# Second routing in two batches, bf16 row tables, rows numbered by partition, last sums on VectorE, and seven more unread products

## Chip, cores and metric

The kernel runs on one core of a Trainium2 chip. The metric is the device time of one execution in microseconds, the median of several runs. A profiled execution lies beside them; all rows below come from that one execution, in microseconds from the start of its span.

## What is computed

Four layers over x of 32 x 64 x 128 (2048 tokens of 128 features), each added to x: a spectral quaternion attention, a mixture of 8 experts with one shared expert (all computed for every token and weighted), a softmax attention with 16 heads over a context, and a second mixture of 8 experts of which each token uses its best two. The last layer is the one that matters most here:

```python
x = x + _L0_xattn_ref(_layernorm(x), ctx, ...)
x = x + _L0_ffn_ref(_layernorm(x), ...)
x = x + _L1_xattn_ref(_layernorm(x), ctx, ctx, mask, ...)
x = x + _L1_ffn_ref(_layernorm(x), router_w, w1, w2)

def _L1_ffn_ref(x, router_w, w1, w2):
    logits = jnp.einsum('nc,ec->ne', xf, router_w)
    probs = jax.nn.softmax(logits, axis=-1)
    top_w, top_i = jax.lax.top_k(probs, TOP_K)          # TOP_K = 2 of 8
    top_w = top_w / jnp.sum(top_w, axis=-1, keepdims=True)
    comb = jnp.einsum('nk,nke->ne', top_w, jax.nn.one_hot(top_i, E))
    h = jax.nn.gelu(jnp.einsum('nc,ech->enh', xf, w1), approximate=False)
    y = jnp.einsum('enh,ehc->enc', h, w2)
    out = jnp.einsum('ne,enc->nc', comb, y)
```

## The kernel before

The program is written engine by engine: SP (SyncE) issues the plain DMAs, GpSimd (POOL) some element work and the indirect DMAs, ScalarE (ACT) copies and activations, VectorE (DVE) element work and reductions, TensorE (PE) products. Each engine runs its list in the order in which it is written, and semaphores order the engines against one another. The 2048 tokens are NT = 16 tiles of P = 128, in NG = 4 groups of GT = 4 tiles; token t*128+p lies in lane p of tile t. `norm_stats(r, g)` and `norm_apply(r, g)` (DVE, L776 and L789) are layer norm r of group g; POOL computes the reciprocal root between them (L543, L545).

Start. POOL clears a block of zeros (L482), the value table V2 of the second attention (L483) and smaller things before its first root. ACT fills `shared` (L625), then copies each of the 16 spectral tiles out of PSUM (`copy_spec`, and the copy at L637). TensorE transforms and projects tile by tile (`transform`, `project`); the first projection also needs DVE's split of the biases (L815 to L832). POOL's fill of V2 with ones (L548) follows its first root. V2 is first needed by `copy_values(0)`.

Second attention. NS = 32 half tiles go through scores, softmax, turned probabilities, values, turned heads and output products, each stage one or two steps behind the other (PE's loop at L1465 with six steps more than NS to drain it). `keep_busy` (L1424) issues full products whose result nothing reads, at the steps listed in KEEP_AT: one product of 128x128 by 128x512 each at n = 2, 3, 5 and 6. DVE's `attend` (L1019) reduces, subtracts, scales the heads, adds the outputs to X (`add_heads`, L1009), and at its last steps does the statistics and normalisations of layer norm 3 (`early_norms`).

Second routing. TensorE turns the normalised groups (`turn_group(2, g)`), ACT copies them to xT, and `logits(1, 2, g)` multiplies them with the router's weights into one bank, group g-1 behind the turn of group g (L1492 to L1496). When all 16 tiles are there, DVE takes the differences to the maximum (`logit_differences`, L909), ACT the exponential (L622), and `route` (L917) finds the two best experts and their shares, in some 16 dependent steps over all 16 tiles.

Row tables. From L1084 to L1145 DVE and two products on TensorE give each of the 2 x 2048 (token, expert) pairs a place in ET = 39 tiles of 128 rows, one expert per tile. To turn places into row numbers, DVE builds `one_hi` (f32, which of the 39 tiles) and `one_lo` (bf16, which of the 128 lanes); POOL multiplies `one_hi` with `tile_s` (L583), DVE multiplies it with `nth_s` (L1128); 64 products of `one_lo` and `row_hi` add up, in `rows_b`, the row number of each place. A place's number is 128 times the tile of its token plus the lane; pairs of the second choice lie 2048 further on.

Expert stage. SP has stored the normalised rows to `normed` in memory, row t*128+p (L465). POOL fetches the rows of eight tiles ahead with indirect DMAs (L579), and then alternates: one fetch, one scatter of a finished tile to `expert_out` (L593). TensorE turns a tile and does two layers of four products; ACT copies the turned tile and applies Gelu (L757, with a table load before the first); DVE copies the expert's weights together (L1151) and the outputs out of PSUM (L1164).

Tail. When all scatters have landed, SP reads `expert_out` back into Y, eight DMAs (L472). For each group DVE adds the first choice times its share (L1169), ACT multiplies the second choice with its share (L761), POOL adds the two (L599), and SP stores the group (L476).

## Time and profile before

| | us |
|---|---|
| median of three runs | 414.31 (413.11 to 415.25) |
| profiled execution | 413.9 |
| its span | 412.1 |

Busy in the span: PE 327.1 us (79%), DVE 229.2 (56%), ACT 172.0 (42%), POOL 146.7 (36%). A busy time is a mean over stages with different limits: in each stage one asks what ends last there. The page cuts the span into 40 slices of about 10.3 us and gives busy tenths, and PEclk, the granted clock of TensorE in tenths. A timeline gives start, duration, engine, line, operation and names; "x4" are four instructions run together, whose duration is from the first's start to the last's end. A bracket at the end says how long the engine was idle before it and what released it. The durations of neighbours can overlap by a little, since each contains its own start and finish.

### The profile page before, as it was taken

Reading aid. Unit: us, or ns where it says so; the run is one execution under the profiler, and the core shown is the slowest. Engines: PE = TensorE matmul, PEld = TensorE weight load, DVE = VectorE, ACT = ScalarE, POOL = GpSimd, SP = SyncE. Lnnn points to the kernel's source line nnn. Section 1 sums busy time; section 2 is a strip of 40 time slices with the busy share of each in tenths; the row PEclk is TensorE's granted clock in tenths of the full one; section 3 lists DMA queues with packets and bytes.
Section 4 is the critical chain, followed back from the end, with each engine's and each line's share of the span. In section 5 each row is a group of like instructions: output and inputs, shape, how many; then the busy total and the mean of one; then the engine's idle time right before and its main releaser. Section 6 shows DMA issues by size and latency. Waiting matters only on the chain.

```text
span 412.1 us, 8062 instructions
## 1 busy us (share of the span) xinstructions
PE 327.1 (79%) x2723; PEld 242.7 (59%) x2723; DVE 229.2 (56%) x683; ACT 172.0 (42%) x343; POOL 146.7 (36%) x174
## 2 busy tenths in 40 slices
PE   0998989889999999999999996612699787887500
PEld 0756557457666676664666665602699777776500
DVE  2728699497845424286777778388143333323132
ACT  8242323532474454446677772100344332332231
POOL 9111120110635422312000004002777777777622
PEclk9999999999999999999999998555599999999955
DMA  7910000000132333466334001100111112112182
GB/s 215 373 19 2 0 0 2 1 2 0 40 77 49 87 97 91 163 222 192 98 97 121 12 2 52 51 1 2 45 53 45 49 49 51 46 49 44 37 228 77
DMA packets 31785, 29.25 MB, mean 71 GB/s; under 512 B 4961, under 2 KB 27687, under 8 KB 31362
## 3 DMA queue, kind: packets, MB, share of 16 engines
q1 hardware_dynamic: 29250, 24.08, 19.8%
q0 software_dynamic: 2496, 4.66, 4.2%
q8 instruction: 23, 0.38, 0.4%
q14 instruction: 16, 0.13, 0.1%
HBM read 21.38 MB, written 7.80 MB: 71 GB/s over the span
## 4 chain that ended last, share of the span: by engine, by line
PE 29%; issue 9%; POOL 8%; DVE 7%; DMA 4%; ACT 1%; SPq 1%; POOLq 0%; ACTq 0%; DVEq 0%
PE bank L1176 20%; POOL arena L579 6%; PE bank L1433 5%; POOL expert_out L593 2%; PE bank L1451 2%; DMA expert_out<-arena,to_i 2%; DMA arena<-normed,from_i 1%; DMA shared<-expert_out 1%; PE bank L1285 1%; DVE shared L1130 1%; DVE shared L1128 1%; SPq L472 1%; PE bank L1457 1%; PE bank L1517 0%; DVE X L1169 0%
## 5 line engine op out<-in xcount | busy, mean ns | idle before, releaser
L605 ACT ACTIVATE arena<-bank 128x128 f32<-128x128 f32 (+1 forms) x71 | 23.1, 352 | 91.1 <-PE bank L1517 61.1
L543 POOL TENSOR_SCALAR veps<-mv 128x4 f32<-128x4 f32 x16 | 4.0, 250 | 147.9 <-DVE mv L786 147.8
L579 POOL DMA_INDIRECT arena<-normed,from_i x39 | 38.4, 986 | 19.8 <-issue 11.0
L593 POOL DMA_INDIRECT expert_out<-arena,to_i x39 | 39.5, 1013 | 12.3 <-issue 11.1
L1176 PE MATMUL bank<-arena 128*128 128x128 f32 x312 | 43.1, 283 | 0.0
L1176 PE MATMUL bank<-w_s,arena 128*128 x312 | 41.8, 278 | 0.0
L1176 PEld LDWEIGHTS bank<-arena 128*128 128x128 f32 x312 | 39.5, 198 | 0.0
L1176 PE MATMUL bank<-W,spec 128*128 128x128 f32 (+1 forms) x128 | 37.8, 439 | 1.8 <-ACT arena L605 1.8
L1176 PEld LDWEIGHTS bank<-w_s,arena 128*128 128x128 f32 x312 | 38.6, 195 | 0.1
L1164 DVE COPY arena<-bank 128x128 f32<-128x128 f32 x39 | 11.4, 292 | 48.7 <-DMA expert_out<-arena,to_i 32.1
L1176 PE MATMUL bank<-xT,up_s 128*128 128x512 f32 x72 | 37.7, 605 | 0.0
L757 ACT ACTIVATE arena<-bank 128x512 f32<-128x512 f32 x39 | 23.3, 597 | 24.8 <-PE bank L1176 24.7
L1151 DVE COPY arena<-w_s 128x512 f32 x39 | 20.9, 536 | 19.3 <-issue 16.1
L605 ACT ACTIVATE Ct<-bank 128x128 f32<-128x128 f32 (+1 forms) x80 | 28.2, 403 | 6.2 <-PE bank L1457 4.3
L1176 PEld LDWEIGHTS bank<-down_s,w_s 128*128 128x128 f32 x192 | 24.8, 191 | 7.6 <-issue 5.5
L727 ACT ACTIVATE qkv<-spec 128x512 f32<-128x512 f32 x32 | 20.2, 631 | 18.9 <-DVE spec L1038 18.9
L1517 PE MATMUL bank<-id_s,arena 128*128 128x128 f32 x39 | 12.4, 318 | 19.3 <-DMA arena<-normed,from_i 17.9
L1176 PEld LDWEIGHTS bank<-W,spec 128*128 128x128 f32 x128 | 19.5, 195 | 11.3 <-issue 10.5
L1176 PE MATMUL bank<-down_s,w_s 128*128 128x128 f32 x192 | 25.8, 277 | 0.4 <-DVE w_s L964 0.4
L1025 DVE TENSOR_REDUCE smax<-bank 128x8 f32<-128x512 f32 x32 | 21.8, 682 | 4.5 <-PE bank L1176 4.4
L685 ACT ACTIVATE w_s<-bank,upb_s 128x512 f32<-128x512 f32 x24 | 16.5, 687 | 17.3 <-PE bank L1176 17.2
L964 DVE TENSOR_TENSOR w_s<-w_s,bank 128x512 f32<-128x512 f32 x20 | 13.4, 678 | 16.4 <-ACT w_s L685 16.3
(199 smaller groups left out, 633.4 us busy)
## 6 DMA issues: line engine op xcount, KB each, us to landing
w_s<-in_w SPq DMA_DIRECT2D x2, 1024.0 KB, 5.8
shared<-expert_out SPq DMA_DIRECT2D x8, 256.0 KB, 5.1
stack<-w_s SPq DMA_DIRECT2D x8, 192.0 KB, 2.8
shared<-stack SPq DMA_DIRECT2D x16, 96.0 KB
stack<-arena SPq DMA_DIRECT2D x8, 192.0 KB, 4.2
arena<-stack SPq DMA_DIRECT2D x16, 96.0 KB
w_s<-in_w SPq DMA_DIRECT2D x2, 768.0 KB, 8.2
X<-in_x_t SPq DMA_DIRECT2D x4, 256.0 KB, 7.2
```

The source lines that it names most:

```text
L579: nc.gpsimd.indirect_dma_start(ex[:, i % NX], None, normed[:, :], bass.IndirectOffsetOnAxis(ap=from_i[:, i:i + 1], axis=0)).then_inc(ex_lo ...
L593: nc.gpsimd.indirect_dma_start(expert_out[:, :], bass.IndirectOffsetOnAxis(ap=to_i[:, i:i + 1], axis=0), ey[:, i % 4], None, bounds_check= ...
L605: return nc.scalar.activation(dst, src, ACT.Copy)
L685: nc.scalar.activation(hid_at(i), up_b[i % 2][:, :], ACT.Silu, bias=upb0_s[:, e:e + 1]).then_inc(hid_ready, 1)
L727: nc.scalar.activation(prb[:, n % 2, :], sdif[:, n % 2].rearrange("p a k -> p (a k)"), ACT.Exp, scale=-SCALE).then_inc(prb_ready, 1)
L757: nc.scalar.activation(ehT[:, i % 2], eup_b[i % 2][:, :], ACT.Gelu).then_inc(eh_ready, 1)
L964: nc.vector.tensor_tensor(hid_at(i), hid_at(i), spread_b[k % 2][:, :], ALU.mult).then_inc(scaled_ready, 1)
L1025: step(nc.vector.tensor_reduce(smax[:, n % 2, :], sv, AX.X, ALU.max))
L1151: nc.vector.tensor_copy(w1_now[:, i % NW], w1_s[:, expert, :, :].rearrange("p k h -> p (k h)")).then_inc(w1_taken, 1)
L1176: return nc.tensor.matmul(dst, lhsT, rhs, start=start, stop=stop, **kw)
L1433: last = nc.tensor.transpose(prbT_b[n % 2][:, j * P:(j + 1) * P], prb[:, n % 2, j * P:(j + 1) * P], id_s[:, :])
L1517: nc.tensor.transpose(ext_b[i % 2][:, 0:P], ex[:, i % NX], id_s[:, :]).then_inc(exT_ready, 1)
```

## The change

- V2 is cleared by ACT, in four copies of zeros behind the tiles 4 to 7, instead of by POOL at its start; POOL's fill with ones moves behind the root of layer norm 1, group 2.
- ACT runs one Silu on a single column before the first layer of experts and one Gelu before the second, so that each table is loaded there.
- KEEP_AT has one product each at n = 33 to 36 more, and three follow the 64 row products; `keep_busy` reads `up0_s` instead of CT.
- TensorE turns groups 0 and 1, then does their logits, then turn and logits of group 2, then of group 3; the last group's logits go to another bank. DVE and ACT route 12 tiles first and then 4.
- `one_hi` is bf16 and 40 wide (EW), as is `row_hi`; DVE's multiplication is split in two halves, since `nth_s` has a column for each choice.
- A token's row in `normed` and `expert_out` is lane*16 + tile: each lane's four tiles of a group are 2 KB in a row. `tile_s` and `nth_s` hold the numbers for that.
- DVE does the last sums, behind its four products of each group; POOL does none.

```diff
-KEEP_AT = {2: 1, 3: 1, 5: 1, 6: 1}
+EW = ET + 1
+KEEP_AT = {2: 1, 3: 1, 5: 1, 6: 1, 33: 1, 34: 1, 35: 1, 36: 1}
...
-        nth_s = sb("nth_s", [P, 1])
+        nth_s = sb("nth_s", [P, TOP])
...
-        one_hi = shared[:, NC * P // 2:NC * (P // 2 + ET)].rearrange("p (n k) -> p n k", n=NC)
+        one_hi = shared[:, NC * P // 2:NC * (P + EW) // 2].bitcast(BF16).rearrange("p (n k) -> p n k", n=NC)
...
+        last_logit_b = bank[2]
...
-                sp.dma_start(normed[g * GC:(g + 1) * GC, :].rearrange("(t p) d -> p t d", p=P),
+                sp.dma_start(normed[:, :].rearrange("(p t) d -> p t d", p=P)[:, g * GT:(g + 1) * GT, :],
                              xn_at(3, g)).then_inc(normed_stored, 16)
...
-                    at = c * TOK + g * GC
-                    sp.dma_start(Y[:, c, g * GT:(g + 1) * GT, :],
-                                 expert_out[at:at + GC, :].rearrange("(t p) d -> p t d", p=P)).then_inc(Y_loaded[g], 16)
+                    rows = expert_out[c * TOK:(c + 1) * TOK, :].rearrange("(p t) d -> p t d", p=P)
+                    sp.dma_start(Y[:, c, g * GT:(g + 1) * GT, :], rows[:, g * GT:(g + 1) * GT, :]).then_inc(Y_loaded[g], 16)
...
-            nc.gpsimd.memset(V2[:, :, :, :], 0.0).then_inc(v2_ready, 1)
...
+            nc.gpsimd.memset(table_s[:, :], 0.0).then_inc(nil_ready, 1)
...
-                if NORMS[n] == (0, 0):
+                if NORMS[n] == (1, 2):
+                    pool.wait_ge(v2_zeroed, 4)
                     for r in range(2):
                         nc.gpsimd.memset(V2[64 * r:64 * r + 64, :, :, PC + r:PC + r + 1], 1.0).then_inc(v2_ready, 1)
...
-            nc.gpsimd.tensor_tensor(row_hi[:, :, 0], one_hi, tile_s[:, :].unsqueeze(2).to_broadcast([P, NC, ET]),
+            nc.gpsimd.tensor_tensor(row_hi[:, :, 0], one_hi, tile_s[:, :].unsqueeze(2).to_broadcast([P, NC, EW]),
...
-            for g in range(NG):
-                v, y = (a.rearrange("p t d -> p (t d)") for a in (X[:, g * GT:(g + 1) * GT, :], Y[:, 1, g * GT:(g + 1) * GT, :]))
-                pool.wait_ge(x_first, g + 1)
-                pool.wait_ge(y_second, g + 1)
-                nc.gpsimd.tensor_tensor(v, v, y, ALU.add).then_inc(x_done, 1)
...
+                if 4 <= j < 8:
+                    b = 8 * (j - 4)
+                    copy(V2[:, b:b + 8, :, :].rearrange("p b h c -> p b (h c)"),
+                         zeros[:, 0:HP * VC].unsqueeze(1).to_broadcast([P, 8, HP * VC])).then_inc(v2_zeroed, 1)
...
+            act.wait_ge(nil_ready, 2)
+            nc.scalar.activation(table_s[:, 2:3], table_s[:, 0:1], ACT.Silu)
             copy_shares(0)
...
-            exp_logits(2, 0, NT)
+            exp_logits(2, 0, NT - GT)
+            exp_logits(3, NT - GT, NT)
+            nc.scalar.activation(table_s[:, 1:2], table_s[:, 0:1], ACT.Gelu)
...
-            logit_differences(2, 1, 0, NT)
-            route(2, 0.0, 0, NT)
+            for k, lo, hi in ((2, 0, NT - GT), (3, NT - GT, NT)):
+                logit_differences(k, 1, lo, hi)
+                route(k, 0.0, lo, hi)
...
-            tt(one_hi, row(ord_s[:, 0:ET], NC), col(spot_hi[:, :], ET), ALU.is_equal).then_inc(one_hi_ready, 1)
+            tt(one_hi, row(ord_s[:, 0:EW], NC), col(spot_hi[:, :], EW), ALU.is_equal).then_inc(one_hi_ready, 1)
             dve.wait_ge(one_hi_ready, 1)
-            ts(row_hi[:, :, 1], one_hi, nth_s[:, 0:1], None, ALU.mult).then_inc(row_hi_ready, 1)
+            ts(row_hi[:, 0:NT, 1], one_hi[:, 0:NT], nth_s[:, 0:1], None, ALU.mult)
+            ts(row_hi[:, NT:NC, 1], one_hi[:, NT:NC], nth_s[:, 1:2], None, ALU.mult).then_inc(row_hi_ready, 1)
...
                 last.then_inc(x_first, 1)
+                dve.wait_ge(x_first, g + 1)
+                dve.wait_ge(y_second, g + 1)
+                v, y = (a.rearrange("p t d -> p (t d)") for a in (X[:, g * GT:(g + 1) * GT, :], Y[:, 1, g * GT:(g + 1) * GT, :]))
+                tt(v, v, y, ALU.add).then_inc(x_done, 1)
...
-                    last = mm(logit_b[f][:, j * NE:(j + 1) * NE], xT[:, j * P:(j + 1) * P], gate_s[f][:, :])
-                if g == NG - 1 or (f == 0 and g == HG - 1):
+                    last = mm((last_logit_b if (f, g) == (1, 3) else logit_b[f])[:, j * NE:(j + 1) * NE], xT[:, j * P:(j + 1) * P], gate_s[f][:, :])
+                if g == NG - 1 or g == (NG - 2 if f else HG - 1):
                     last.then_inc(logits_ready[f], 1)
...
-                    mm(dst, id_s[:, :], CT[:, 0:dst.shape[1]])
+                    mm(dst, id_s[:, :], up0_s[:, 0:GT, :].rearrange("p e d -> p (e d)"))
...
-            for g in range(NG):
+            turn_group(2, 0)
+            turn_group(2, 1)
+            logits(1, 2, 0)
+            logits(1, 2, 1)
+            for g in range(2, NG):
                 turn_group(2, g)
-                if g >= 1:
-                    logits(1, 2, g - 1)
-            logits(1, 2, NG - 1)
+                logits(1, 2, g)
...
             last.then_inc(rows_ready, 1)
+            keep_busy(bank[5][:, :], 3)
...
-        "tile_rows": np.tile(np.arange(0, TOP * TOK, P, dtype=np.float32), (P, 1)),
-        "nth": np.arange(1, P + 1, dtype=np.float32)[:, None], "tile_starts": np.tile(np.arange(0, TOK, P, dtype=np.float32), (P, 1)),
+        "tile_rows": np.tile(np.arange(1, NT + 1, dtype=np.float32), (P, TOP)),
+        "nth": np.arange(0, TOK, NT, dtype=np.float32)[:, None] + np.array([0, TOK], np.float32), "tile_starts": np.tile(np.arange(0, TOK, P, dtype=np.float32), (P, 1)),
```

## Rows read from the trace of the kernel before

**Rows 1.** The page's part 2, 40 slices of 10.3 us, busy tenths

```profile
ACT  8242323532474454446677772100344332332231
...
POOL 9111120110635422312000004002777777777622
```

**Rows 2.** Timeline of the start: start us, duration us, engine, line, operation, names

```profile
1.17 3.94 POOL L483 MEMSET V<- 128x4608 f32 x1
...
5.70 0.38 DVE L786 BATCH_NORM_AGGREGATE mv<-stats 128x2 f32<-128x6 f32 x4
...
8.98 1.26 DVE L800 TENSOR_SCALAR xn<-X,mv,rstd 128x128 f32<-128x128 f32 x4 [2.90 <-POOL rstd L545]
...
15.07 0.22 DVE L832 CAST dcb<-dcs 96x128 bf16<-96x128 f32 x1
...
16.35 0.44 PE L1176 MATMUL bank<-bsplit,dcb 96*128 96x128 bf16 x2
```

**Rows 3.** Timeline of ScalarE, select's copy and the first Silu's load

```profile
27.86 1.07 ACT L605 ACTIVATE bres<-sel_s 96x1024 bf16<-96x1024 f32 x1
...
79.49 1.28 ACT L685 ACT_TABLE_LOAD   x1 [0.37 <-PE bank L1176]
```

**Rows 4.** Busy time by stretch: PE, PEld, DVE, ACT, POOL, then PEclk, DMA, GB/s

```profile
248.70:253.70 5.00, 1.98 (x10) 1.27 (x10) 4.44 (x24) 0.83 (x3) 1.68 (x3) 0.98 0.15 44
...
254.00:264.00 10.00, 10.00 (x49) 9.70 (x47) 4.40 (x23) 2.39 (x4) 2.63 (x4) 0.50 0.26 79
```

**Rows 5.** The chain that ended last, 185 to 193 us: an unread product

```profile
191.31 0.87 PE bank L1176 x2
```

**Rows 6.** Timeline, the last normalisation, the last turn, the last eight logit tiles

```profile
257.92 1.12 DVE L800 TENSOR_SCALAR CT<-X,mv,rstd 128x128 f32<-128x128 f32 x4 [0.49 <-POOL rstd L545]
...
259.96 1.09 PE L1285 MATMUL bank<-id_s,CT 128*128 128x128 f32 x4
...
260.85 3.42 PE L1176 MATMUL bank<-gate_s,xT 128*128 128x8 f32 x16
```

**Rows 7.** Timeline of VectorE, sum and last product of two routings (eight, sixteen tiles)

```profile
72.67 0.22 DVE L930 TENSOR_REDUCE lsum<-lexp 128x8 f32<-128x64 f32 x1
...
75.97 0.22 DVE L956 TENSOR_TENSOR comb<-prob,above 128x64 f32<-128x64 f32 x1
...
265.30 0.29 DVE L930 TENSOR_REDUCE lsum<-lexp 128x16 f32<-128x128 f32 x1 [0.38 <-ACT lexp L622]
...
269.92 0.29 DVE L956 TENSOR_TENSOR comb<-prob,above 128x128 f32<-128x128 f32 x1
```

**Rows 8.** Timeline, the two row table products

```profile
278.16 2.99 DVE L1128 TENSOR_SCALAR shared<-shared,nth_s 128x1248 bf16<-128x1248 f32 x1
...
278.20 2.29 POOL L583 TENSOR_TENSOR shared<-shared,tile_s 128x1248 bf16<-128x1248 f32 x1 [20.39 <-DVE shared L1126]
```

**Rows 9.** Timeline of GpSimd, its first and last scatter

```profile
299.42 1.02 POOL L593 DMA_INDIRECT expert_out<-arena,to_i  x1 [0.70 <-issue]
...
389.53 0.98 POOL L593 DMA_INDIRECT expert_out<-arena,to_i  x1 [0.30 <-issue]
```

**Rows 10.** Timeline of the tail

```profile
395.49 1.14 DVE L1169 SCALAR_TENSOR_TENSOR X<-shared,share,X 128x128 f32<-128x128 f32 x4 [7.43 <-DMA shared<-expert_out]
...
400.18 3.87 DVE L1169 SCALAR_TENSOR_TENSOR X<-shared,share,X 128x128 f32<-128x128 f32 x8 [0.66 <-DMA shared<-expert_out]
...
401.86 1.28 ACT L761 ACTIVATE shared<-shared,share 128x128 f32<-128x128 f32 x4 [0.40 <-DMA shared<-expert_out]
...
404.13 1.26 POOL L599 TENSOR_TENSOR X<-X,shared 128x512 f32<-128x512 f32 x1 [0.75 <-DVE X L1169]
```

**Rows 11.** DMA queue: packets, MB, share of 16 engines; 391.8 to 401.9, 403 to 412.1

```profile
q1 hardware_dynamic: 4364, 2.36, 83.9%
...
q1 hardware_dynamic: 288, 0.52, 15.3%
```

**Rows 12.** One line's durations, ns min/median/max: a sum of 128x512 on VectorE

```profile
L846 DVE TENSOR_TENSOR arena<-arena x8: 677/692/693, 30.6 to 93.7; 128x512 f32<-128x512 f32 x8
```

## What I expected before the run

> **What bounds the kernel now.** I read the page's slices first [rows 1]: GpSimd (POOL), idle or nearly so for most of the span, is at seven tenths in every slice from 28 to 36. So there are regions with different limits: a start, a long middle up to about 248 us that the change leaves alone, and a last third made of a serial chain on VectorE (DVE), a stage paced by POOL, and a tail. I read the start and the last third in the timeline.
>
> At the start DVE's first normalisation stands idle for 2.90 us until POOL has the reciprocal root, and POOL is late because it first clears V2 for 3.94 us [rows 2]. From 254 to 264 us TensorE works without a gap at a granted clock of 0.50 of full speed, 1.2 GHz instead of 2.4 [rows 4]; it had been at 2.4 GHz while it was 40% busy (1.98 of 5.00 us). DVE waits there for the last logits, which end at 264.27, 5.2 us after its own last normalisation [rows 6]. Then routing and tables run on DVE. POOL issues 78 indirect transfers, first eight fetches and then 70 that take turns: from 299.42 to 389.53 these are (389.53-299.42)/70 = 1.287 us each, of which 0.30 is gap [rows 9]. That is a pure POOL bound. The tail runs from 391.8 on, where the expert outputs are read back [rows 11], to POOL's last sum at 404.13+1.26 = 405.39 [rows 10].
>
> **Start: V2 cleared by ScalarE (ACT).** POOL's fills follow one another, so without those 3.94 us they are all done when DVE's statistics end, at 5.70+0.38 = 6.08. The root's two steps took about 1.4 us, up to 8.98-0.1; they can start at 6.2 now, so DVE goes on at 7.7 instead of 8.98: 1.3 us earlier. The first projection then meets the next limit: its bias product started at 16.35 and needs DVE's cast ending at 15.07+0.22 = 15.29, whose chain began right behind the normalisation at 8.98+1.26 = 10.24 and needs loads of its own, which no row shows landing earlier [rows 2]. If that chain doesn't move, 16.35-15.29 = 1.06 is left. I take 1.0; bounds 0.5 (half of it) and 1.3. ACT pays four copies of 1152 elements a lane. The nearest row, 1024 elements, took 1.07 us [rows 3], so 1.2 us each, in ACT's gaps between the tiles 4 to 7: the slices there (3 and 4) show ACT two to three tenths busy [rows 1]. I cost it at nothing; without that cover it is 4 x 1.2 = 4.8. The fill with ones moves behind POOL's seventh root, in slice 8, where POOL is busy one tenth and then idle for a slice [rows 1]; its new wait for ACT's clears is long over by then: nothing.
>
> **Table loads ahead of need.** The Silu load of 1.28 us came while ACT had just waited for TensorE [rows 3]. Loaded earlier it gives between 0 and 1.28; I take 0, because the copy of shares now queues behind it and gets about 1 us later. The Gelu load moves out of the first expert tile. It is worth 0 as long as POOL paces that stage.
>
> **Four unread products at the end of the attention.** One such product cost 0.87 us at full clock [rows 5]; four are 3.5 us, put into the 5.00 us in which TensorE was idle for 5.00-1.98 = 3.02 [rows 4]. Each stands ahead of a turn or an output product for which DVE waits, so not all of the idle time can be used. DVE was 4.44 of 5.00 us busy, so the first two delays fall into DVE's own work, while the last two push the last two head sums. I take 0.65 us on the path (bounds 0 and 3.5). In return the clock should stay at 2.4 GHz up to the last logits. At half clock a group of four turns took about 1.1 and a group of logits 3.42/2 = 1.71 [rows 6]; at full clock I use half, 0.55 and 0.86.
>
> **Second routing in two batches.** Working forward: the last normalisation ended at 257.92+1.12 = 259.04 and ends at 259.7 now. Turn, copy (0.6) and logits of group 2 follow the third one (258.1), in TensorE's new order, so the first twelve tiles are ready at 258.1+0.55+0.7+0.9 = 260.3, after DVE is free. Duration of a routing: from its sum to its last product, 16 tiles took 269.92+0.29-265.30 = 4.91, eight took 75.97+0.22-72.67 = 3.52 [rows 7], so 0.174 a tile and 2.13 fixed. With the difference and exponential before it (from the logits' end at 264.27 to 265.30 for 16; my estimate for eight, by the same slope, is 0.85) a batch costs 2.9+0.19n: 5.2 for twelve, 3.65 for four, 8.8 together where one took 5.9. The split adds 2.9 us to DVE's chain. It ends at 260.4+8.8 = 269.2, before 269.92+0.29 = 270.2: 1.0 us gained, of which I keep 0.9. The split pays only if its first batch starts before 270.2-8.8 = 261.4. With the faster clock alone one batch would end near 262.0+5.9 = 267.9, so I count the split as a loss of some 1.3 inside a gain. Bounds for this whole part: -2.4 (first rival) and 1.1.
>
> **bf16 row tables.** The scaling on DVE took 2.99 us beside POOL's 2.29, and ended (278.16+2.99 = 281.15) 0.66 after POOL's end at 278.20+2.29 = 280.49 [rows 8]: DVE stood still while POOL ran. Its two bf16 halves can at best shorten the 0.66, to about 0.45. The four comparisons behind it then start about 0.2 earlier, less a little for rows of 40 instead of 39: 0.1 us. The upper bound is the whole 2.4 of standing still. The Trainium skill (SBUF — State Buffer, Who interferes with whom) says that such pairs hold a shared port exclusively, and that a DVE instruction with two SBUF inputs also waits for a GpSimd instruction that reads SBUF; by that the comparisons would wait for POOL even if the two halves went first, and the sum would be the same 0.1. The trace agrees: in the tail DVE's eight fused products beside POOL's sum took 3.87 us, four without it 1.14 [rows 10].
>
> **Three products after the row products.** At half clock 3 x 1.74 = 5.2 us from about 286.5 to 291.7. The next thing on TensorE is the turn of the first fetched tile, which has to be issued and land first. If they overrun, POOL's eight issues before 299.42 (some 10 us) cover it. In return the first expert tile runs at full clock, and POOL's idle 0.70 before its first scatter becomes the usual 0.30 [rows 9]: 0.4 (bounds 0 and 0.7).
>
> **Rows numbered by partition, last sums on DVE.** Reading back was limited by the transfers: 4364 packets in 10.1 us at 83.9% of 16 engines are 10100 x 0.839 x 16 / 4364 = 31 ns for mostly 512 bytes; the final stores, 288 packets in 9.1 us at 15.3%, cost 77 ns for mostly 2 KB [rows 11]. Now 2 MB are 1024 packets of 2 KB: 1024 x 77/16 = 4.9 us instead of 4096 x 31/16 = 7.9. If the transfers begin about 1.3 after 391.8, the four groups land near 394.7, 396.0, 397.3 and 398.6; the last had landed just before ACT's products at 401.86 [rows 10]. DVE then sets the end: a group is four products in 1.14 (ACT takes 1.28 for its four [rows 10]), a settling of 0.1 and a sum of 0.69 (nearest row [rows 12], the same shape on DVE), 1.92 in all, the first 2.1 because it waits for ACT's four products. Behind that wait stand the next group's products, and SP's store waits for the sum. End: 394.7+2.1+3 x 1.92 = 402.6 against 405.39: 2.8 us (bounds 1.2, third rival, and 3.1). The stores of the normalised rows get the same packets; they follow the normalisations that end at 259 and are read 30 us later: nothing.
>
> **Sum.** 1.0+0.9+0.1+0.4+2.8 = 5.2. The profiled execution took 413.9 (span 412.1 and 1.8 around it), 0.4 below the median of 414.31 and inside 413.11 to 415.25. 413.9-5.2 = 408.7.
>
> **Rivals.**
> 1. The clock falls all the same. For: TensorE was 40% busy before it fell, and the copies between turn and logits still leave it idle. Against: the products fill most of the 3.02 us. Then turns and logits keep 1.1 and 1.71, the first batch starts at about 263.8 and the second ends at 263.8+8.8 = 272.6, 2.4 later than before. Time: 408.7+3.3 = 412.0.
> 2. The bf16 halves and the comparisons get past POOL: 2.3 more, 406.4. Against: the two rows that ended in step with POOL.
> 3. The longer rows bring nothing: the groups land as before (third 400.18, fourth 401.86 [rows 10]), and DVE ends at 400.18+2.1+1.92 = 404.2, a gain of 1.2. Time: 408.7+1.6 = 410.3. Against: 31 and 77 ns per packet. Beside it stands the Trainium skill (DMA: Bandwidth & Descriptors, Specifications), which puts the smallest transfer for line rate at 512 bytes; by that, reading back is already at its rate.
> 4. Slower: an indirect issue gets dearer, as its 128 rows now lie 16 rows and more apart. The place is POOL's stage of 78 issues; from 5.2/78 = 0.067 us each it eats all gains. At 0.1 it is 7.8 us: 416.5. Against: the pitch was 1.287 over 70 issues whatever rows they named [rows 9], and transfers hide behind eight buffers.
>
> **How the numbers follow.** Forecast 0.60, rivals 0.12, 0.10, 0.13, 0.05. The forecast's own bounds (0.5 to 1.3, 0 to 1.1, 0 to 0.3, 0 to 0.7, 2.3 to 3.1) give 407.4 to 411.1. To hold 8 in 10 the range takes in rivals 2 and 3 and reaches rival 1: 406.0 to 412.0. A measurement here can tell about 0.5% (2 us) from no change; faster by more, under 411.8, holds the forecast, rivals 2 and 3 and a little of rival 1: 0.85; within it 0.10; slower 0.05.
>
> **What would show it.** Right: DVE's first normalisation near 7.7; granted clock 1.00 from 254 to 260; two chains of routing of about 5.2 and 3.65 that end near 268 (1.0 earlier by the start); the scaling still ending with POOL; a pitch of 1.287 in POOL's stage; Y landing within 5.5 us, and DVE's last sum 12 us after the read-back began. Wrong: a clock of 0.50 at the logits, halves that end before POOL, another pitch.

## The result and the profile after

The changed kernel takes 407.69 us (median of four runs, 407.12 to 408.76), the kernel before, run beside it, 414.07 us: a ratio of 0.985 (95% interval 0.981 to 0.988). The forecast was 408.7. The profiled execution after took 407.57 us with a span of 405.8; before it was 413.9 with 412.1. So 6.3 us of span are gone, against the 5.2 of the sum, but they did not go where the sum had put them.

The span can be cut at five instructions that both kernels have. Each number is the difference of two starts or ends in the two timelines; the first, for instance, is the start of the last normalisation, 257.92 in [rows 6] and 257.19 below:

| stretch | before | after | gained |
|---|---|---|---|
| start to last normalisation | 257.92 | 257.19 | 0.73 |
| last normalisation to first fetch | 30.78 | 31.26 | -0.48 |
| first fetch to last scatter | 100.83 | 100.35 | 0.48 |
| last scatter to first load of expert outputs | 2.26 | 2.26 | 0 |
| first load to end of the last sum | 13.60 | 11.99 | 1.61 |
| last sum to end of the span | 6.71 | 2.75 | 3.96 |

The first fetch and the first load of the kernel before, then the first fetch of the changed kernel (its first load stands with the tail below):

```profile
288.70 1.24 POOL L579 DMA_INDIRECT arena<-normed,from_i  x1 [8.20 <-DVEq L1145]
...
391.79 5.58 SPq L472 DMA_DIRECT2D shared<-expert_out  x8
```

```profile
288.45 1.24 POOL L582 DMA_INDIRECT arena<-normed,from_i  x1 [8.02 <-DVEq L1152]
```

The largest line of the table is one that the prediction has no term for, and the routing, which should have gained, lost. The lines of the profile after that answer to those of before follow, stage by stage.

Start, timeline of the changed kernel (start, duration, engine, line, operation, idle time before and its releaser), to be read against [rows 2]:

```profile
7.47 1.12 DVE L805 TENSOR_SCALAR xn<-X,mv,rstd 128x128 f32<-128x128 f32 x4 [1.58 <-POOL rstd L547]
9.99 0.73 DVE L820 TENSOR_SCALAR W<-W 128x64 f32<-128x64 f32 x6 [1.41 <-DMA dcs<-in_dcsel]
...
15.07 0.24 PEld L1187 LDWEIGHTS bank<-bsplit,dcb 96*128 96x128 bf16 x2 [0.52 <-DVE dcb L837]
15.22 0.44 PE L1187 MATMUL bank<-bsplit,dcb 96*128 96x128 bf16 x2
```

The first normalisation starts 1.5 us earlier, then DVE waits 1.41 us for a load. TensorE's load of weights now waits 0.52 us for DVE's last cast, and the bias product is 1.13 us earlier.

The end of the second half, timelines of TensorE, ScalarE and VectorE of the changed kernel; before it was [rows 6, 7]:

```profile
254.54 1.97 PE L1187 MATMUL bank<-gate_s,xT 128*128 128x8 f32 x16 [0.34 <-ACT xT L602]
256.76 1.12 PE L1296 MATMUL bank<-id_s,CT 128*128 128x128 f32 x4 [0.25 <-DVE CT L805]
258.65 1.85 PE L1187 MATMUL bank<-gate_s,xT 128*128 128x8 f32 x8 [0.78 <-ACT xT L602]
260.36 1.09 PE L1296 MATMUL bank<-id_s,CT 128*128 128x128 f32 x4
262.23 1.85 PE L1187 MATMUL bank<-gate_s,xT 128*128 128x8 f32 x8 [0.78 <-ACT xT L602]
...
261.49 0.60 ACT L602 ACTIVATE xT<-bank 128x512 f32<-128x512 f32 x1 [2.98 <-PE bank L1296]
261.98 0.27 ACT L619 ACTIVATE lexp<-ldif 128x96 f32<-128x96 f32 x1
...
257.19 1.12 DVE L805 TENSOR_SCALAR CT<-X,mv,rstd 128x128 f32<-128x128 f32 x4 [0.49 <-POOL rstd L547]
260.54 0.26 DVE L917 TENSOR_REDUCE lmax<-bank 128x12 f32<-128x96 f32 x1 [2.23 <-PE bank L1187]
260.83 0.26 DVE L919 TENSOR_TENSOR ldif<-bank,lmax 128x96 f32<-128x96 f32 x1
262.29 0.25 DVE L935 TENSOR_REDUCE lsum<-lexp 128x12 f32<-128x96 f32 x1 [1.20 <-ACT lexp L619]
266.53 0.19 DVE L917 TENSOR_REDUCE lmax<-bank 128x4 f32<-128x32 f32 x1
269.89 0.19 DVE L961 TENSOR_TENSOR comb<-prob,above 128x32 f32<-128x32 f32 x1
```

The first logit group of eight tiles (16 records) takes 1.97 us, the third and the fourth, of four tiles each, 1.85: these two run at half the clock. Busy time by stretch of the changed kernel (columns as in [rows 4]) shows where the granted clock fell from 1.00 to 0.50:

```profile
255.00:256.00 1.00, 1.00 (x12) 1.00 (x11) 0.91 (x7) 0.00 (x0) 0.78 (x3) 1.00 0.00 0
256.00:257.00 1.00, 0.75 (x6) 0.66 (x6) 0.70 (x3) 0.00 (x0) 1.00 (x1) 0.64 0.00 0
257.00:258.00 1.00, 0.88 (x4) 0.47 (x3) 0.81 (x4) 0.09 (x1) 0.09 (x1) 0.50 0.46 174
```

In the kernel before it was at 0.50 throughout 254 to 264 [rows 4]; here it falls about 256.5. Another wait is new: the first batch's differences end at 261.09, but their exponential starts at 261.98, because it stands behind the last turn's copy (261.49) in ScalarE's list, and that copy waits for the last turn. DVE stands idle for 1.20 us. The weights are done at 270.08, against 270.21 before.

Row tables of the changed kernel (DVE, then POOL), to be read against [rows 8]:

```profile
278.05 2.56 DVE L1134 TENSOR_SCALAR shared<-shared,nth_s 128x640 bf16<-128x640 bf16 x1
280.54 0.37 DVE L1135 TENSOR_SCALAR shared<-shared,nth_s 128x640 bf16<-128x640 bf16 x1
...
278.09 2.34 POOL L586 TENSOR_TENSOR shared<-shared,tile_s 128x1280 bf16<-128x1280 bf16 x1 [21.01 <-DVE shared L1132]
```

Of two halves with the same number of elements, the one beside POOL takes 2.56 us and the other 0.37. The second ends at 280.91, 0.48 after POOL. First and last scatter, to be read against [rows 9]:

```profile
298.78 1.02 POOL L596 DMA_INDIRECT expert_out<-arena,to_i  x1 [0.31 <-issue]
...
388.80 0.98 POOL L596 DMA_INDIRECT expert_out<-arena,to_i  x1 [0.30 <-issue]
```

The tail of the changed kernel (SP's queue, then DVE), to be read against [rows 10], and the first DMA queue from the first load to 401.2 us (packets, MB, share of 16 engines), against [rows 11]:

```profile
391.06 3.95 SPq L476 DMA_DIRECT2D shared<-expert_out  x8
...
395.64 1.14 DVE L1176 SCALAR_TENSOR_TENSOR X<-shared,share,X 128x128 f32<-128x128 f32 x4 [8.31 <-DMA shared<-expert_out]
397.02 0.69 DVE L1181 TENSOR_TENSOR X<-X,shared 128x512 f32<-128x512 f32 x1 [0.24 <-ACT shared L766]
...
402.36 0.69 DVE L1181 TENSOR_TENSOR X<-X,shared 128x512 f32<-128x512 f32 x1
...
q1 hardware_dynamic: 1440, 2.62, 79.7%
```

The packets are a third as many, and yet the first group starts 4.58 us after the first load is issued, not 3.70 (395.49-391.79) as before. From there DVE goes through the four groups almost without a pause, and its last sum ends at 403.05; POOL's ended at 405.39.

### The profile page after: what moved, and what is told of

It is laid out like the page before. It is cut to its first block, busy times and chain, and to the rows that moved or that the text cites. A ratio compares the mean times of both kernels' runs of the same rounds, so it can differ in the third digit from the quotient of the medians.

```text
span 405.8 us, 8114 instructions
## 1 busy us (share of the span) xinstructions
PE 331.4 (82%) x2737; PEld 241.0 (59%) x2737; DVE 232.1 (57%) x704; ACT 176.3 (43%) x350; POOL 137.6 (34%) x170
## 4 chain that ended last, share of the span: by engine, by line
PE 26%; DVE 10%; issue 9%; POOL 8%; DMA 5%; ACT 1%; POOLq 0%; SPq 0%; DVEq 0%; ACTq 0%
PE bank L1187 18%; POOL arena L582 6%; PE bank L1444 5%; POOL expert_out L596 2%; DMA expert_out<-arena,to_i 2%; PE bank L1462 2%; DMA arena<-normed,from_i 2%; DVE shared L1137 1%; DMA shared<-expert_out 1%; PE bank L1296 1%; DVE X L1176 1%; DVE X L1181 1%; DVE shared L1134 1%; DVE stats L788 1%; DVE CT L805 0%
## 5 line engine op out<-in xcount | busy, mean ns | idle before, releaser
L1187 PE MATMUL bank<-arena 128*128 128x128 f32 x312 | 41.5, 276 | 0.0
L1187 PEld LDWEIGHTS bank<-arena 128*128 128x128 f32 x312 | 37.8, 191 | 0.0
L1531 PE MATMUL bank<-id_s,arena 128*128 128x128 f32 x39 | 12.1, 311 | 15.9 <-DMA arena<-normed,from_i 15.3
```

The costliest lines, as they stand in the source:

```text
L1187: return nc.tensor.matmul(dst, lhsT, rhs, start=start, stop=stop, **kw)
L1531: nc.tensor.transpose(ext_b[i % 2][:, 0:P], ex[:, i % NX], id_s[:, :]).then_inc(exT_ready, 1)
```

## The experiments

All runs but the third start from the changed kernel. The edits are shown shortened. Ratios are to the kernel before, run beside each on the same chip; that of the changed kernel is 0.985 (0.981 to 0.988). Beside the twelve runs the kernel before took 413.94, 414.87 or 415.17 us, so differences of a microsecond between runs are better read from the ratios than from the times.

### Who ends the program: three runs

The 3.96 us gained behind the last sum needed a cause. The first run puts the last sums back on POOL, the second leaves them on DVE and gives POOL one tiny fill behind them, the third takes the kernel before and moves the sums alone.

```
# 1: the sums on GpSimd again
-  dve: tt(v, v, y, ALU.add).then_inc(x_done, 1)
+  pool: nc.gpsimd.tensor_tensor(v, v, y, ALU.add).then_inc(x_done, 1)
# 2: one fill on GpSimd, last
+  pool.wait_ge(x_done, NG)
+  nc.gpsimd.memset(table_s[:, 0:1], 0.0)
# 3: the kernel before, with
-  pool: nc.gpsimd.tensor_tensor(v, v, y, ALU.add).then_inc(x_done, 1)
+  dve: tt(v, v, y, ALU.add).then_inc(x_done, 1)
```

> The changed kernel with one part undone: the last sums are back on GpSimd. In the traces the span ended 6.7 us after GpSimd's last sum before the change (405.39 to 412.1) and 2.75 us after VectorE's last sum in the changed kernel (403.05 to 405.8), although the final store lands 2.3 us after its issue in both. Theory A (GpSimd needs some 6 us after its last instruction before the program can end, and the change hides that): the last sum ends about 1 to 2 us later than 403.05 and the span ends 6.7 us after it, near 411; the time is 5 to 6 us over that of the changed kernel. Theory B (only the sums themselves got shorter): the span ends 2.75 us after the last sum, near 407.

> The changed kernel, sums on VectorE, with one tiny fill added on GpSimd that waits for the last sum. Nothing waits for the fill. Theory A (GpSimd's end of program starts after its last instruction and takes some 6 us): the span ends about 6.5 us after the fill, near 409.8, 4 us later than without it. Theory B (GpSimd's sums were slow, its end is free): no change, 405.8 within 0.3.

> The kernel before with only the last sums moved to VectorE. By my prediction's step the sums alone give 1.2 us (VectorE ends at 404.2 instead of 405.39). Theory A: 1.2 plus some 4 us, because the span then ends with the store's landing, 2.75 us after the last sum: about 407 for the span, 5.2 us less than before. Theory B: 1.2 us less, span near 411.

Measured, in this order: 413.52 us (ratio to before 1.000, 0.998 to 1.002), 411.92 us (0.9945, 0.992 to 0.997) and 409.13 us (0.990, 0.987 to 0.993). POOL's last instruction in the first run and the last ones of both engines in the second, from their timelines:

```profile
403.80 1.26 POOL L602 TENSOR_TENSOR X<-X,shared 128x512 f32<-128x512 f32 x1 [0.75 <-DVE X L1181]
```

```profile
403.94 0.10 POOL L599 MEMSET table_s<- 128x1 f32 x1 [14.00 <-DVE X L1183]
...
403.18 0.69 DVE L1183 TENSOR_TENSOR X<-X,shared 128x512 f32<-128x512 f32 x1
```

The spans are 411.7 and 410.7. From the end of POOL's last instruction to the end of the span it is 411.7-405.06 = 6.64 and 410.7-404.04 = 6.66; in the kernel before, 412.1-405.39 = 6.71. Where POOL had ended with the last scatter (389.78 in the changed kernel) the span ends 2.7 us after DVE's last sum: 2.75 there, 406.1-403.40 = 2.70 in the third run. A fill of 0.10 us, for which no work waits, gave back 4.2 of the changed kernel's 6.4 us of gain (411.92 against 407.69). The last store is not what ends the span there: in the kernel before it is issued at 405.4 and lands 2.3 us later, at 407.7, while the span goes on to 412.1; in the changed kernel it lands at 405.4 in a span of 405.8. Theory A holds: the cost hangs on how late POOL does its last work and not on the sums; what passes in those 6.65 us no row shows. As an estimate from these figures, POOL's last instruction would be free in the changed kernel if it ended by 405.8-6.65, about 399 us. Moving the sums alone brought 4.8 us (413.94 to 409.13), and the whole change without that move 0.4, which is no difference: in the total, the move is all of the gain that stands clear of the noise. (The profile of the third run is of an execution of 407.95 us, below its median, and shows 6.0 us of gain in the span.)

### Rows numbered by partition

```
-  sp.dma_start(Y[:, c, g*GT:(g+1)*GT, :], rows[:, g*GT:(g+1)*GT, :])             # 2 KB runs
+  sp.dma_start(Y[:, c, g*GT:(g+1)*GT, :],
+               expert_out[at:at + GC, :].rearrange("(t p) d -> p t d", p=P))     # 512-byte runs
   # likewise the store of the normalised rows and the constants of the row tables
```

> The changed kernel with the rows of the two buffers in memory numbered by tile again, 512 bytes at a time. If the 2 KB rows shorten the read-back as I predicted (groups landing 1.3 us apart instead of 1.9), the last sum comes 1.2 to 1.6 us later than in the changed kernel. If they bring nothing, because VectorE's 1.78 us a group sets the pace and the first group lands as late as before, it comes within 0.4 us. GpSimd's pitch of 1.286 us stays in both cases.

407.54 us (0.985, 0.982 to 0.988), the same as with 2 KB. The tail of this run, SP's queue and DVE:

```profile
390.89 5.70 SPq L476 DMA_DIRECT2D shared<-expert_out  x8
...
394.59 1.14 DVE L1177 SCALAR_TENSOR_TENSOR X<-shared,share,X 128x128 f32<-128x128 f32 x4 [7.43 <-DMA shared<-expert_out]
...
397.41 1.14 DVE L1177 SCALAR_TENSOR_TENSOR X<-shared,share,X 128x128 f32<-128x128 f32 x4 [0.74 <-DMA shared<-expert_out]
...
402.34 0.69 DVE L1182 TENSOR_TENSOR X<-X,shared 128x512 f32<-128x512 f32 x1
```

With small pieces the first group comes 3.70 us after the first load, as before the change, and the second group is waited for (0.74); with large ones the first comes at 4.58 and nothing is waited for later. Both end some 12 us after the load (12.14 and 11.99), at the pace of DVE, which starts a group every 1.78 us. By the prediction's page of the Trainium skill (DMA: Bandwidth & Descriptors, Specifications) 512 bytes already have line rate; the trace agrees as far as the end of the tail goes, and no further, since DVE sets that end.

### One batch again

```
-  for k, lo, hi in ((2, 0, NT - GT), (3, NT - GT, NT)):
-      logit_differences(k, 1, lo, hi); route(k, 0.0, lo, hi)
+  logit_differences(2, 1, 0, NT); route(2, 0.0, 0, NT)        # one exponential, one bank of logits
```

> The changed kernel with its second routing in one batch over 16 tiles again, the logits of all groups in one bank and one exponential; the rest as after. Theory S (the split earned almost nothing as it stands: the first batch gains a start 3.5 us earlier, but its exponential stands behind the last turn's copy in ScalarE's list, 0.8 us, and the split's second batch adds its own 3.55 us): one batch begins at the last logit's end, about 264.2 us, takes the 5.9 us that the single batch took before, and the weights are done at 270.1 against 270.08 with two batches; total 407.7, within 0.4 of after. Rival T (the split saves what it was costed at, 2.9 us plus 0.19 us for each of the 12 tiles taken ahead, less the wait): the weights are done 1.3 us later, 271.4, and the total is 409.0.

408.17 us (0.985, 0.982 to 0.987). From the start of the last normalisation to the end of the weights it takes 270.44-257.62 = 12.82 us, with two batches 270.08-257.19 = 12.89. In both profiles the clock had fallen by the third turn, which took 1.11 and 1.12 us, so the two compare. As the change stands, the split earns nothing.

### Without the four products

```
-  KEEP_AT = {2: 1, 3: 1, 5: 1, 6: 1, 33: 1, 34: 1, 35: 1, 36: 1}
+  KEEP_AT = {2: 1, 3: 1, 5: 1, 6: 1}
```

> The changed kernel without its four unread products ahead of the last turns (around 247.6 to 252.3 us); the three others and the rest as after. Theory C (the products kept the granted clock at full until the first eight logit tiles were done, and no longer): the clock falls near 253.4 us as in the kernel before, the first logits and turns up to 256.5 us run at the lower level and take 1 to 1.9 us longer on TensorE, of which the norms on VectorE hide most, since the last turn waits for the last norm; the last norm ends 0.2 us earlier, the routing's weights are done between 0.2 us earlier and 0.4 later: total 407.5 to 408.1. Rival D (the clock of the first logits sets the routing's start): the weights are done 0.9 us later or more, total 408.6 or above.

410.38 us (0.990, 0.987 to 0.993): rival D, though this interval and that of the changed kernel overlap by 0.001, so that the stage has to decide. Busy time by stretch (as above) and TensorE's timeline of this run:

```profile
252.00:253.00 1.00, 0.45 (x1) 0.18 (x1) 1.00 (x5) 0.20 (x1) 0.00 (x0) 0.50 0.67 252
```

```profile
255.55 3.56 PE L1187 MATMUL bank<-gate_s,xT 128*128 128x8 f32 x16
...
264.41 1.85 PE L1187 MATMUL bank<-gate_s,xT 128*128 128x8 f32 x8 [0.78 <-ACT xT L602]
```

The clock has fallen ahead of the last turns, between 249 and 250 us, the first logits take 3.56 us instead of 1.97, and TensorE, not the last normalisation, is now what the rest waits for: the third turn, which waited 0.25 us for the normalisation in the changed kernel, follows the logits without a gap. From the start of the last normalisation to the end of the weights it takes 272.26-257.54 = 14.72 us, 1.8 more than with the products (12.89). So they pay in this stage, and ahead of it they cost little: from the first of the last turns to the last normalisation it is 257.19-247.48 = 9.71 us with them and 257.54-247.60 = 9.94 without. Part of that 9.94 is the low clock (two turns took 0.45 us instead of 0.30); the kernel before, whose clock fell only after 253, had 9.48, so at most 0.23 is their price.

But the kernel before, without them, had 12.29 for that stretch, and its last logits ended 264.27-257.92 = 6.35 us behind the start of the last normalisation; here it is 266.26-257.54 = 8.72, and 264.08-257.19 = 6.89 with the products. In the order of before the last turn ran ahead of the third group's logits, and eight logit tiles followed without a gap [rows 6]. In the new one each turn is followed by its copy on ScalarE, for which TensorE stands 0.78 us idle twice, and by its own logits. By these timelines the order costs up to 2.4 us at the lower clock, and the products win most of that back; the old order within the changed kernel wasn't tried.

### The exponential ahead of the copy

```
-  for g in range(NG): copy_turned(2, g)
-  exp_logits(2, 0, NT - GT)
+  for g in range(NG - 1): copy_turned(2, g)
+  exp_logits(2, 0, NT - GT)
+  copy_turned(2, NG - 1)
```

> The changed kernel with one exchange in ScalarE's list: the first batch's exponential stands ahead of the last turn's copy. Theory E (the exponential waited for that copy, not for its logit differences): VectorE's idle time ahead of the first batch's sums of exponentials falls from 1.20 to about 0.4 us, the last logits end no later than 264.2 us, both batches end 0.8 us earlier (269.3 in place of 270.1), and the total falls by 0.8 to 406.9. Rival F (the last copy now waits for the exponential, and with it the last turn's logits): the second batch begins later by what the first gains, and the total stays at 407.7.

```profile
261.36 0.28 ACT L619 ACTIVATE lexp<-ldif 128x96 f32<-128x96 f32 x1 [2.61 <-DVE ldif L920]
261.72 0.60 ACT L602 ACTIVATE xT<-bank 128x512 f32<-128x512 f32 x1
...
261.67 0.25 DVE L936 TENSOR_REDUCE lsum<-lexp 128x12 f32<-128x96 f32 x1 [0.35 <-ACT lexp L619]
```

DVE's idle time falls from 1.20 to 0.35 us, and from the last normalisation to the weights it takes 269.47-257.43 = 12.04 us, 0.85 less; the third turn took 1.12 us here too, so the clock is not the reason. So theory E holds for the stage. The total doesn't show it: 407.61 us (0.983, 0.980 to 0.986). In the profiled execution the last scatter is 0.59 us earlier than in the changed kernel, but the first group's rows land 5.19 us after the load instead of 4.58, and the last sum ends at 403.06, as before. Why the rows landed later there stays open; over the nine runs with 2 KB pieces and the sums on DVE this delay lies between 4.34 and 5.27 us.

### All row table products on VectorE

```
-  pool: nc.gpsimd.tensor_tensor(row_hi[:, :, 0], one_hi, tile_s..., ALU.mult)
+  dve:  tt(row_hi[:, :, 0], one_hi, col(tile_s[:, :], EW), ALU.mult)       # ahead of the two halves
```

> The changed kernel with the third product of the row tables on VectorE as well (in bf16), none of them on GpSimd. Theory G (the first half of the products by the two new offsets took 2.56 us only because GpSimd's product ran beside it, since the second half, alone, took 0.37): VectorE takes about 1.5 us for the added product (the comparisons of 1280 elements in the line above took 1.49) and 0.37 to 0.5 for each half, so that the comparisons of the low part begin at about 280.4 us in place of 280.83, and the total falls by 0.4 to 407.3. Rival H (the first half is slow by itself, from its operands): 1.5 + 2.56 + 0.37 us, the comparisons begin at 282.4, and the total rises by 1.6 to 409.3.

```profile
277.54 1.49 DVE L1131 TENSOR_TENSOR shared<-shared,tile_s 128x1280 bf16<-128x1280 bf16 x1
278.95 0.38 DVE L1132 TENSOR_SCALAR shared<-shared,nth_s 128x640 bf16<-128x640 bf16 x1
279.25 0.38 DVE L1133 TENSOR_SCALAR shared<-shared,nth_s 128x640 bf16<-128x640 bf16 x1
279.54 4.63 DVE L1135 TENSOR_TENSOR shared<-ord_s,spot_lo 128x1024 bf16<-128x1024 f32 x4
```

Both halves take 0.38 us now, and from the start of the weights' last product to the comparisons it is 279.54-269.38 = 10.16 us, against 280.83-269.89 = 10.94: doing all the work on one engine is 0.78 us faster than sharing it. The first half was slow because POOL's product ran, not by its operands. The total is 406.70 us (0.982, 0.979 to 0.985; the changed kernel's interval overlaps it). Not all of its profile's gain is the tables': the first fetch came 1.27 us earlier (287.18 against 288.45), but the clock fell after 259 in this profile, and the stretch ahead of the weights took 11.86 us instead of 12.89. The rule of the Trainium skill that the prediction weighed (SBUF — State Buffer, Who interferes with whom: such a pair of instructions holds a shared port exclusively) fits these rows.

### The clear of V2 and the three products

```
# clear back on GpSimd                                  # without the three products
+  nc.gpsimd.memset(V2[:, :, :, :], 0.0)                -  keep_busy(bank[5][:, :], 3)
-  act: copy(V2[:, b:b + 8], zeros), four times
```

> The changed kernel with the clear of V2 back on GpSimd, second in its list, in place of ScalarE's four copies; the rest as after. Theory I (the 3.9 us clear held up GpSimd's square roots and with them the first norm, and all that follows keeps the delay): the first norm begins 1.0 to 1.5 us later (8.98 us in place of 7.47), the first of the last turns in attention 1.0 us later (248.4 in place of 247.48), and the last sum too: total 408.7. Rival J (a wait further on swallows the delay): the total stays within 0.3 of 407.7.

With the clear on POOL the first normalisation starts at 9.01 as before, and the first of the last turns at 248.13, 0.65 us later than in the changed kernel (247.48). The total is 409.58 us (0.988, 0.986 to 0.990), above the changed kernel, with overlapping intervals. That turn, however, lies between 247.38 and 248.43 in the eleven profiles that have the new start (mean 247.82, and 248.44 and 248.46 with the start of before). What moves it is the bias product: in those eleven and in this run the turn comes 232.26 to 232.31 us after the bias product's start (232.09 and 232.10 with the start of before), so all but 0.2 us of what the start gains there arrives. The bias product itself starts between 15.11 and 16.13 in the eleven (mean 15.53). DVE's wait for its load, 1.41 us in the profile above, lies between 0.92 and 2.27 in them, and in the latest of them TensorE waited 1.26 us for the split biases. With the clear on POOL the bias product starts at 15.86, before the change at 16.35: theory I's delay is there, but of the 1.54 us at the normalisation 0.64 are left at the bias product, and all of it stays. So the start brings 0.6 us in the mean. How much of it is the clear's, and how much that of the fill with ones, which ran beside the first normalisation before, this one profile doesn't settle: the eleven differ by more than that among themselves.

> The changed kernel without its three unread products behind the row products (286.05 to 291 us); the rest as after. Theory K (they keep the granted clock at full for the first turn, up products and output of the expert stage, which decide when the first scatter starts): the first turn near 291.6 us runs at the lower level, the first scatter waits 0.3 to 0.4 us longer, as before (0.70 us idle ahead of it), and the stage keeps that to its end: total 408.1. Rival L (only the fetches' pitch on GpSimd decides): the last scatter starts at the same distance from the first fetch as in after (100.35 us), total 407.7.

Total 408.15 us (0.984, 0.982 to 0.986), which can't tell the theories apart. Busy time by stretch and POOL's first scatter of this run:

```profile
292.00:294.00 2.00, 1.52 (x8) 1.43 (x8) 0.00 (x0) 0.55 (x2) 1.39 (x3) 0.50 0.12 33
```

```profile
298.94 1.02 POOL L596 DMA_INDIRECT expert_out<-arena,to_i  x1 [0.58 <-issue]
```

The same stretch of the changed kernel:

```profile
292.00:294.00 2.00, 1.29 (x10) 1.12 (x11) 0.00 (x0) 0.57 (x3) 1.39 (x3) 1.00 0.13 41
```

With the products the clock was 1.00, and the first scatter came 10.33 us after the first fetch, here 10.59 (298.94-288.35), in the kernel before 10.72. So the products account for 0.26 of the 0.39 gained there. The last scatter comes 100.32 us after the first fetch, and 100.35 with the products, as rival L has it. But one pair can't settle whether POOL's stage keeps the 0.26: from the first scatter to the last the eleven kernels with the three products took 89.64 to 90.30 us. Over all eleven runs that start from the changed kernel the distance from first fetch to last scatter lies between 99.96 and 100.63 us, in the kernel before and the third run it was 100.83 and 100.72. Up to the first scatter these two took 10.72 and 10.80, the kernels with the products 10.31 to 10.41; behind it they took 90.11 and 89.92, no more than the others. So what the change gained in this stage lies ahead of the first scatter.

### The pieces that hold, together

From the changed kernel: the exponential first, the tables on DVE, and one unread product behind each of the last three turns, so that TensorE has work while ScalarE copies. A second kernel has the 512-byte rows as well.

```
   turn_group(2, 1)
+  keep_busy(bank[4][:, :], 1)
   logits(1, 2, 0); logits(1, 2, 1)
   for g in range(2, NG):
       turn_group(2, g)
+      keep_busy(bank[4][:, :], 1)
       logits(1, 2, g)
```

> The changed kernel with three edits: the first batch's exponential ahead of the last turn's copy, the third product of the row tables on VectorE, and an unread product behind each of the last three turns (into a bank that nothing reads then). Theory M (the clock falls at about 256.5 us for lack of work on TensorE between the turns, and a product in each gap holds it up): turn and logits of the third and fourth group run at full clock, 0.66 and 1.0 us in place of 1.1 and 1.85, the first batch begins near 259.4 us in place of 260.54, the weights are done near 268.1 in place of 270.08, the comparisons of the low part begin 10.1 us after that; 2.8 us earlier at the first fetch, and the total is 405.0 if the tail keeps all of it. Rival N (the clock falls there all the same, and the products only stand in the way): the exponential's 0.8 us and the table's 0.8 us remain, less some 0.4 us, total 406.6.

> The run beside it (exponential first, tables on VectorE, a product behind each of the last turns) with rows numbered by tile again, in pieces of 512 bytes. Theory O (the pieces of 2 KB make the first group's rows land 1.0 to 1.5 us later, which an earlier last scatter cannot mend): the first group's sum starts 3.7 us after the first load is issued in place of 4.6 to 5.3, VectorE is then the bound for the tail less the later groups' waits, and the last sum ends up to 0.6 us earlier than in the run beside it: total 404.4 if that one gives 405.0. Rival P (VectorE and the last group's rows set the tail in both): the last sum ends at the same distance from the first load's issue, within 0.2 us, and both have the same total.

405.73 us (0.977, 0.976 to 0.978) and 404.83 us (0.976, 0.974 to 0.979). TensorE's timeline and busy time by stretch of the first:

```profile
258.67 1.03 PE L1186 MATMUL bank<-gate_s,xT 128*128 128x8 f32 x8
259.55 0.64 PE L1295 MATMUL bank<-id_s,CT 128*128 128x128 f32 x4
260.03 1.02 PE L1186 MATMUL bank<-up_s,id_s 128*128 128x512 f32 x2
261.23 1.03 PE L1186 MATMUL bank<-gate_s,xT 128*128 128x8 f32 x8 [0.18 <-ACT xT L599]
```

```profile
262.00:263.00 1.00, 0.26 (x3) 0.17 (x2) 0.97 (x10) 0.00 (x0) 0.00 (x0) 1.00 0.00 0
```

The clock stays at 1.00 past the last logits, which take 1.03 us instead of 1.85, and the stretch from the last normalisation to the weights is 268.42-257.67 = 10.75 us, 2.1 less than in the changed kernel and 1.5 less than in the kernel before. It is also 1.1 less than the shortest of the seven kernels that have this stage as the changed kernel has it (11.86 to 12.89). With the tables the first fetch comes 2.4 us earlier than in the changed kernel (286.02 against 288.45), and the total falls by 2.0, by the ratios by 0.8% or 3.2. The interval of this version lies below that of the changed kernel and of the kernel before. The row size again moves the first group (391.83-388.27 = 3.56 us after the load, against 5.12) and hardly the end (12.28 against 12.51), nearer to rival P than to theory O; their intervals overlap.

## Why the prediction was right and where it was wrong

The total came within 1.0 us of the forecast by luck, because a missing gain and an unforeseen one nearly cancelled: the five terms, which should have given 5.2 us, gave 6.3-4.0 = 2.3, and 4.0 came from the end of the program.

- **The end of the program, wrong.** The sum took the time from the last sum to the end as the same in both kernels. The row was at hand: POOL's last sum ends at 405.39 in a span of 412.1 [rows 10], and the prediction never asked which engine's end those 6.7 us belong to. The first two runs show that they come behind POOL.
- **Routing and four products, wrong: no gain.** 0.9 us of gain were expected and 0.8 lost: 0.60 between the last normalisation and the weights (12.29 to 12.89) and 0.23 ahead of it (9.48 to 9.71 from the first of the last turns). In the seven kernels that have this stage in common the loss is 0.4 in the mean, since the clock fell later in four of them. Three steps failed. "The clock should stay at 2.4 GHz up to the last logits": it fell at about 256.5, with gaps of 0.78 us between the turns and their logits, so rival 1 came half true. Without the four products it came whole: the second batch ended at 272.26, where rival 1 had put 272.6 (the first began at 262.72, put at 263.8, and again waited for its exponential). "The first twelve tiles are ready at 260.3, after DVE is free" came out (260.54), but the batch took 5.96 us from there, not 5.2, since the exponential queued behind the last copy in ScalarE's list, and the step had moved the exponential without asking what stands ahead of it. And the new order on TensorE was costed by its first batch alone; it puts two copies on the path. The slope was right: the second batch took 3.55 us, predicted 3.65. The split itself neither gained nor lost at the clock as it was (one batch: 12.82 against 12.89); the loss of some 1.3 that the prediction gave it was for the full clock, and no run shows one batch there. The products' price of 0.65 was too high: by the stretch ahead of the last normalisation it is at most 0.23.
- **Start, right in size.** 1.0 predicted; 0.96 at the first of the last turns in this profile, 0.6 in the mean of eleven, with bounds of 0.5 and 1.3. The bias product came at 15.22, predicted 15.29, and the limit was the one named, the chain with loads of its own. ScalarE's four copies took 1.16 to 1.20 us each, as priced, and held up nothing: 1.16 us of the gain are still there at 80 us, as the next point shows.
- **Silu's load, right.** It runs ahead now, and the residual sum behind the first up products moves from 81.25 to 80.09, 1.16 earlier, where the bias product was already 1.13 earlier: nothing.
- **Row tables, right in size.** 0.1 predicted; from the weights to the first fetch 18.49 us became 18.37. The first half ended 0.18 after POOL and the second 0.48, predicted about 0.45, so rival 2 fell. The upper bound of 2.4 us, for never standing still, is not to be had by taking the product from POOL: DVE then pays 1.49 for it, and 0.78 is left.
- **Expert stage, right in size, its reason shown in part.** 0.4 predicted and 0.48 measured, and POOL's idle 0.70 did become 0.31. Without the three products it is 0.58, so they are the larger part of it; where the rest comes from is open, and so is whether the last scatter keeps their part. Rival 4 fell. The prediction divided the time from the first scatter to the last by 70 issues, but between 70 starts lie 69 steps: 90.02/69 = 1.305 us each, 90.11/69 = 1.306 before.
- **Tail, mis-sized.** 2.8 predicted, 1.6 measured. "The four groups land near 394.7" failed: the price of 77 ns a packet came from the final stores, a queue nearly empty (15.3%); in the row of the tail above it is 10.14 x 0.797 x 16/1440 us = 90 ns, and neither says when the first group is complete. Rival 3 held for the rows: pieces of 512 bytes give the same time. Its price of 1.2 for the sums on DVE was too low; alone on the kernel before they shortened this stretch by 13.60-11.70 = 1.9 us (from the load at 391.70 to 403.40), so all of the 1.6 is theirs.

## What to carry to other kernels

Account for the time between the last instruction and the end of the span, and ask behind which engine it lies: a small piece of work on an engine that is otherwise done can cost microseconds there. When a step is cut into two, write down the in-order list of each engine that serves it and look at what stands ahead of the first part; here one exchange in ScalarE's list was worth 0.85 us of its stage. And unread products ahead of a stretch are not enough where that stretch has gaps of its own: here the clock held to the end of the logits in the two runs that put a product into each gap as well.

## What was not expected of the hardware

After POOL's last instruction the span ran on for 6.64 to 6.71 us in three kernels, whether that was a sum of 1.26 us or a fill of 0.10; after DVE's last sum, with POOL long done, for 2.67 to 2.79 in eleven. The clock's fall is not fixed by TensorE's list: with the same work up to there it came at about 256 us in the run without the three products, 256.5 in the changed kernel and 257 in the run with the late fill, after 258 in the runs with the sums on POOL and with small rows, and after 259 in those with the clear on POOL and with the tables on DVE. From the last normalisation to the weights it took 12.88 and 12.89 us in the first three, 12.43 and 12.32 in the next two, and 11.92 and 11.86 in the last two. So two profiles of this stage compare only where the clock fell alike. And the first group's rows, 2 KB pieces by the same loads, were there 4.34 to 5.27 us after the first issue, and no row shows why.
